# Token phases of a two-layer attention kernel: centring in the weights, statistics by bn_stats, one unrolled pass

**Profile.** How to read it: one execution, slowest core, us unless ns; L and a number is a source line. 1 busy time by engine, 2 the same in 40 slices (tenths; PEclk the granted TensorE clock), 3 DMA queues, 4 the chain that set the end, 5 groups by cost and what they waited for, 6 DMA issues and landing times. The chain is left out here.

```text
span 3174.8 us, 49320 instructions
## 1 busy us (share of the span) xinstructions
PE 2582.3 (81%) x19082; PEld 858.5 (27%) x19082; DVE 2110.2 (66%) x2921; ACT 1568.5 (49%) x2870; POOL 2081.7 (66%) x865
## 2 busy tenths in 40 slices
PE   5478599999999999958686699999999999860256
PEld 1245122222222222224343122222222222240135
DVE  3456677777777777746565677777777777658434
ACT  3455255555555555535464355555555555550012
POOL 0333588888888888834454488887878888740473
PEclk9989799999999999969898799999999999975557
DMA  2758212211311221145454414123222321170237
GB/s 54 157 187 255 60 44 70 59 48 45 84 48 44 69 60 48 44 148 184 141 175 161 102 44 100 44 57 83 62 57 58 86 57 44 44 253 0 63 100 263
DMA packets 242318, 293.61 MB, mean 92 GB/s; under 512 B 65207, under 2 KB 174007, under 8 KB 238759
## 3 DMA queue, kind: packets, MB, share of 16 engines
q1 hardware_dynamic: 199280, 263.27, 30.0%
q0 software_dynamic: 6144, 16.85, 1.7%
q10 hardware_dynamic: 36672, 10.45, 1.4%
HBM read 180.75 MB, written 111.57 MB: 92 GB/s over the span
## 5 line engine op out<-in xcount | busy, mean ns | idle before, releaser
L1386 POOL TENSOR_TENSOR bias<-bias 128x2048 f32<-128x2048 f32 x160 | 725.1, 4532 | 165.9 <-ACT bias L1358 151.7
L1176 DVE TENSOR_REDUCE row_min_kf<-PS 128x1 f32<-128x1024 f32 x532 | 625.8, 1219 | 287.6 <-PE PS L1168 286.1
L832 DVE CUSTOM_DVE_ANT_0 PS<-PS,bias 128x1024 f32<-128x1024 f32 x532 | 645.7, 1245 | 196.2 <-PE PS L820 194.7
L1028 ACT ACTIVATE prob_af<-PS 128x512 f32<-128x512 f32 x1024 | 555.9, 594 | 414.7 <-PE PS L950 414.7
L1358 ACT ACTIVATE bias<-PS 128x512 f32<-128x512 f32 x1024 | 557.0, 596 | 411.4 <-PE PS L1284 411.4
L1056 POOL TENSOR_TENSOR acc_af<-acc_af,prob_af 128x2048 f32<-128x2048 f32 x128 | 581.5, 4543 | 52.3 <-ACT prob_af L1028 38.4
L1284 PE MATMUL PS<-stacks_kf 128*128 128x512 f16 x2048 | 532.1, 382 | 2.8 <-ACTq L85 2.4
L943 PE MATMUL PS<-QS_af,KS_af 128*128 128x512 f16 x1024 | 329.2, 386 | 10.0 <-PEq L85 3.3
L1284 PEld LDWEIGHTS PS<-stacks_kf 128*128 128x128 f16 x2048 | 157.0, 97 | 442.8 <-ACT bias L1358 291.9
L976 PE MATMUL PS<-prob_af,V_af 128*32 128x512 f32 x2048 | 272.7, 605 | 0.3 <-ACT prob_af L1028 0.3
L1304 PE MATMUL PS<-bias,V_kf 128*32 128x512 f32 x2048 | 272.8, 604 | 0.0
(11 more groups left out here) (186 smaller groups left out, 3386.3 us busy)
## 6 DMA issues: line engine op xcount, KB each, us to landing
stacks_kf<-query_key_halves SPq DMA_DIRECT2D x119, 256.0 KB, 7.1
query_key_halves<-stg SPq DMA_DIRECT2D x32, 768.0 KB, 3.8
xin<-in_x SPq DMA_DIRECT2D x38, 512.0 KB, 5.2
query_key_halves<-stg SPq DMA_DIRECT2D x32, 512.0 KB, 7.8
values<-vst SPq DMA_DIRECT2D x32, 512.0 KB, 3.4
KS_af<-query_key_halves SPq DMA_DIRECT2D x51, 256.0 KB, 4.8
QS_af<-query_key_halves SPq DMA_DIRECT2D x51, 256.0 KB, 7.0
oin<-attended_halves SPq DMA_DIRECT2D x18, 512.0 KB, 4.6
```

What stands on the lines that cost most here:

```text
L832: nc.vector.tensor_tensor_reduce(out=max_ps[n % 2], in0=max_ps[n % 2], in1=bias[:, g * HG + j, z:z + N], scale=-1.0, scalar=3.0e38, op0=AL ...
L1028: nc.scalar.activation(prob[:, n % PR, head, :], score_ps[s % 3], ACT.Exp).then_inc(exps, 1)
L1176: nc.vector.tensor_reduce(row_min[:, m:m + 1], max_ps[n % 2], AX.X, ALU.min).then_inc(max_read, 1)
L1386: nc.gpsimd.tensor_tensor(acc[:, u % 2], so_far, prob[:, n % PR], ALU.add).then_inc(acc_ok, 1)
```

**Timings so far.**

| what | value |
|---|---|
| time, median of 3 runs | 3173.16 us (3172.48 to 3180.19) |
| profiled execution, its own time / span of its trace | 3176.59 us / 3174.8 us |
| PE busy | 2582.3 us (81%) |
| DVE busy | 2110.2 us (66%) |
| POOL busy | 2081.7 us (66%) |
| ACT busy | 1568.5 us (49%) |
| granted clock of PE, mean | 0.913 |
| stretch 110 to 320 us (first token phase): PE busy, clock, GB/s | 163.56 us of 210, 0.89, 206 |
| stretch 1390 to 1740 us (second token phase): PE busy, clock, GB/s | 264.44 us of 350, 0.88, 163 |

**Reference program.**

```python
# layer 0: normalise over channels, 8 heads, relative bias, residual
xn = (x - mean(x, 1)) / sqrt(var(x, 1) + EPS) * gamma
q, k, v = split(w_qkv @ xn, 3)
attn = softmax(q.k * scale + bias)          # bias: a small net over relative positions
x = w_out @ (attn.v) + x
# layer 1, on tokens t = x as [B, 1024, 256]
t = t + attention(ln(t), W, b)              # scores (q.k + q.e[i-j]) / sqrt(32), e sinusoidal
t = t + experts(ln(t), gate_weight, experts) # Sinkhorn gates, top-k of tokens per expert
```

**Patch.** The centring (x - mean) becomes a product of the weights with I - 1/C, done once in the setup between the products of the bias net. In the phases the fp32 tokens are transposed on PE, bn_stats and bn_aggr on DVE read them from PSUM, ACT takes the root, DVE the reciprocal, and one fp32 product per 128 tokens broadcasts it; DVE scales the tokens in one instruction and ACT and POOL split them. In the second phase bias and rotation are applied by DVE directly from PSUM; the layer 1 queries and keys carry a factor 16 that the second attention divides out. The loop and the block of first loads are gone: one block with 16 chunks.

```diff
@@ setup
+            def centre_weights(pe, j):
+                _, st, k, cols, _, normed = WJ[j]            # 8 jobs: 6 of 512 columns, 2 of 256
...
+                for k_ in range(KT):
+                    last = nc.tensor.matmul(PS[:, 4 + j % 4, 0:cols.stop - cols.start], cen[:, int(k_ != k), :], st[:, k_, cols],
+                                            start=(k_ == 0), stop=(k_ == KT - 1))
+                last.then_inc(w_mid, 1)
...
                         nc.tensor.matmul(PS[0:rows, n % 4, 0:RC], w_, src[:, c * RC:(c + 1) * RC],
                                          start=True, stop=True).then_inc(net_mm, 1)
+                        if 0 <= n - NR < len(WJ):
+                            centre_weights(pe, n - NR)
...
@@ token_phase
-                order += (var + first + mean + rsd + second + v, a + first + var + second + rsd + mean + v,
-                          var + mean + g_ + rsd)[kind]
+                order += (qk[0:2] + tp + qk[2:] + v[0:1] + bc + v[1:],
+                          qk[0:3] + proj + qk[3:last_qk] + tp + qk[last_qk:] + v[0:1] + bc + v[1:])[kind]
...
-                with nc.Fori(0, B // TB_) as i:
-                    with nc.Block() as block:
+                with nc.Block() as block:
...
+                elif what == "tp":
+                    for t in range(2):
+                        for k in range(KT):
+                            tok = slice((2 * m + t) * P, (2 * m + t + 1) * P)
+                            last = nc.tensor.transpose(ps[:, t * C + k * P:t * C + (k + 1) * P],
+                                                       xin[:, u % XR, k, tok], idf[:])
+                elif what == "bc":
+                    pe.wait_ge(rstd_ok, u + 1)
+                    for t in range(TT):
+                        last = nc.tensor.matmul(ps[:, t * P:(t + 1) * P], rs[:, u % 2, t:t + 1].broadcast_to([P, P]),
+                                                idf[:], start=True, stop=True)
...
@@ DVE
+                elif what == "tp":
...
+                    for t in range(2):
+                        nc.vector.bn_stats(st6[:, u % 2, 2 * m + t, :], bank(name)[:, t * C:(t + 1) * C]).then_inc(bn, 1)
+                    for t in range(2 * m, 2 * m + 2):
+                        dve.wait_ge(bn, TT * u + t + 1)
+                        nc.vector.bn_aggr(mv[:, u % 2, t, :], st6[:, u % 2, t, :]).then_inc(agg, 1)
+                elif what == "bc":
...
+                    nc.vector.tensor_tensor(xn[:, u % 2], xin[:, u % XR], bank(name).unsqueeze(1).broadcast_to(
+                        [P, KT, CH]), ALU.mult).then_inc(scaled, 1)
...
+                    if w == 1:
+                        nc.vector.scalar_tensor_tensor(out=tf[:, s % 2, 1, :], in0=bank(name), scalar=b_,
+                                                       in1=rots[:, 1, tok], op0=ALU.add,
+                                                       op1=ALU.mult).then_inc(turned, 1)
...
@@ POOL
+                def add(s):
+                    pool.wait_ge(turned, 2 * (s + 1))
+                    if s >= 2:
+                        pool.wait_ge(r_low, s - 1)
+                    nc.gpsimd.tensor_tensor(rf[:, s % 2, :], tf[:, s % 2, 0, :], tf[:, s % 2, 1, :],
+                                            ALU.add).then_inc(added, 1)
...
@@ second attention
-                                nc.scalar.activation(prob[:, n % PR, j, :], score_ps[s % 2], ACT.Exp,
-                                                     scale=-1.0).then_inc(exps, 1)
+                                nc.scalar.activation(prob[:, n % PR, j, :], score_ps[s % 2], ACT.Exp,
+                                                     scale=-1.0 / (W1S * W1S)).then_inc(exps, 1)
```

More of the change, by code:

```diff
@@ L121, in build @@
             net_mm, net_act, net_dve = ssem("net_mm"), ssem("net_act"), ssem("net_dve")
-            w_scaled, w_high, w_low = ssem("w_scaled"), ssem("w_high"), ssem("w_low")
+            centring, g_scaled, w_mid, w_high, w_low = (ssem(n) for n in ("centring", "g_scaled", "w_mid", "w_high", "w_low"))
+            cen = es.enter_context(nc.sbuf_tensor("set_centring", [P, 2, P], F32))
+            WJ = []
+            for n, cols in ((2, slice(0, CH)), (2, slice(CH, 2 * CH)), (0, slice(0, CH)), (0, slice(CH, 3 * C))):
+                scale = -QS * W1S if n == 2 and cols.start == 0 else (WS, WS, W1S)[n]
+                for k in range(KT):
+                    WJ.append((WL[n][1], WL[n][2], k, cols, scale, n == 0))
             tab_out, e_out, e_high, e_low, win_out = (ssem(n) for n in ("tab_out", "e_out", "e_high", "e_low", "win_out"))
@@ L162, in _ @@
                 sp.wait_ge(cst_in, 48)
+            def centre_weights(pe, j):
+                _, st, k, cols, _, normed = WJ[j]
+                if j == 0:
+                    pe.wait_ge(w_in, 16 * len(WL))
+                    pe.wait_ge(centring, 2)
+                if j >= 4:
+                    pe.wait_ge(w_low, j - 3)
+                if normed:
+                    pe.wait_ge(g_scaled, KT)
+                for k_ in range(KT):
+                    last = nc.tensor.matmul(PS[:, 4 + j % 4, 0:cols.stop - cols.start], cen[:, int(k_ != k), :], st[:, k_, cols],
+                                            start=(k_ == 0), stop=(k_ == KT - 1))
+                last.then_inc(w_mid, 1)
             @block.tensor
@@ L184, in _ @@
                                              bias=b_).then_inc(net_act, 1)
+                        j = n - NR
+                        if 0 <= j < len(WJ):
+                            wd, _, k, cols, scale, _ = WJ[j]
+                            act.wait_ge(w_mid, j + 1)
+                            nc.scalar.activation(wd[:, 0, k, cols], PS[:, 4 + j % 4, 0:cols.stop - cols.start], ACT.Copy,
+                                                 scale=scale).then_inc(w_high, 1)
                 act.wait_ge(net_act, NETL)
@@ L187, in _ @@
                 act.wait_ge(e_in, 16)
-                nc.scalar.copy(e_p[:, 0, :], e_f).then_inc(e_high, 1)
+                nc.scalar.activation(e_p[:, 0, :], e_f, ACT.Copy, scale=W1S).then_inc(e_high, 1)
                 act.wait_ge(cst_in, 48)
[L190 to L193, removed]
+                act.wait_ge(w_in, 16 * len(WL))
+                nc.scalar.activation(wout_p[:, 0], WL[1][2], ACT.Copy, scale=WS).then_inc(w_high, 1)
                 act.wait_ge(mir_out, 128)
@@ L205, in _ @@
                 nc.gpsimd.memset(ones[:], 1.0 / C)
-                nc.gpsimd.memset(ones_h[:], 1.0 / C)
                 nc.gpsimd.memset(eps[:], EPS)
+                nc.gpsimd.memset(cen[:, 1, :], -1.0 / C).then_inc(centring, 1)
+                pool.wait_ge(cst_in, 48)
+                pool.wait_ge(centring, 1)
+                nc.gpsimd.tensor_tensor(cen[:, 0, :], idf[:], cen[:, 1, :], ALU.add).then_inc(centring, 1)
             @block.vector
@@ L217, in _ @@
                                                        op1=ALU.max).then_inc(net_dve, 1)
+                        if n == NR - 1:
+                            dve.wait_ge(g_in, 16)
+                            dve.wait_ge(w_in, 16 * len(WL))
+                            for k in range(KT):
+                                nc.vector.tensor_scalar(WL[0][2][:, k, :], WL[0][2][:, k, :], gam[:, k:k + 1], None,
+                                                        ALU.mult).then_inc(g_scaled, 1)
+                        j = n - NR
@@ L221, in _ @@
[L221 to L228, removed]
@@ L290, in token_phase @@
[L290 to L294, removed]
@@ L310, in wait_tokens @@
[L310 to L318, removed]
-                order = []
[L322 to L329, removed]
+                sems = [ssem(n) for n in ("full", "res", "bn", "agg", "std", "rstd_ok", "scaled", "high", "low", "q_high",
+                                          "q_low", "turned", "added", "r_high", "r_low", "vals", "rot_in", "bias_in")]
@@ new lines, in token_phase @@
+                (full, res, bn, agg, std, rstd_ok, scaled, high, low, q_high, q_low, turned, added, r_high, r_low, vals,
+                 rot_in, bias_in) = sems
+                loaded, x_stored = ([ssem(f"{n}{i}") for i in range(XR)] for n in ("loaded", "x_stored"))
+                o_loaded = [ssem(f"o_loaded{i}") for i in range(OR)]
+                stored, v_stored = ([ssem(f"{n}{i}") for i in range(2)] for n in ("stored", "v_stored"))
+                sems += loaded + x_stored + o_loaded + stored + v_stored
@@ L330, in token_phase @@
+                order = []
+                for u in range(-2, NCH):
+                    c = u + 2
+                    proj = [("proj", c, m) for m in range(NP)] if c < NCH else []
+                    tp = [("tp", c, m) for m in range(2)] if c < NCH else []
+                    bc = [("bc", c, 0)] if c < NCH else []
+                    qk = [("qk", u, m) for m in range(NQ)] if u >= 0 else []
                     v = [("v", u, m) for m in range(NV)] if u >= 0 else []
```

(169 more changed lines are left out.)

494 lines of the change are left out of this document (109 added, 385 removed).

**Effect.** The kernel after takes 3033.45 us (median of 4 runs, 3032.13 to 3037.55) against 3175.38 us for the kernel before, run beside it. The profiled execution took 3037.55 us, and its trace spans 3035.7 us. The mean granted clock of PE went from 0.913 to 0.919.

The account below looks back on a forecast made before the run. TensorE was taken to carry the token phases, idling where its feeders are late. Terms -28 -30 -35 -12 +16 +6 +13 = -70 us, plus a few for the clock: 3173 - 75 = 3098 us, range 3068 to 3132 us.

Parts of the forecast that it names:

- The wait for 1/std: Second token phase: TensorE waits 51.9 us in all for the rounded 1/std; new order and lighter engines return 35 us.
- The slow stretch behind the wait: Whole kernel: a denser TensorE should hold its clock, a few us beyond the -70 us sum, giving 75 us off.
- The seams: Between the two loop iterations: TensorE idles 28 us in the first phase, about 30 us in the second; unrolling removes both.
- The bias load: First pass: the full bias load, beside stores that already fill the queues, may cost 6 us.
- The first loads: Start of each token phase: loads no longer sit behind a block of their own, 6 us saved in each.
- Dearer statistics on TensorE: Each chunk: fp32 transposes and broadcasts cost about 0.5 us more than the products they replace, 16 us over 32 chunks.
- The forecast's way to a slower kernel: Each of 32 chunks: TensorE waits 3 us for the strictly ordered chain; with dearer setup, 3190 us; chance of slower 0.04.
- The setup: Before the tables: centring adds about 19 us between the small net's products, later weight work shrinks some 6 us; 13 lost.

**Why the prediction was wrong.**

The direction was right, but the gain of 142 us was nearly twice the 75 us forecast, and outside the range. The main cause of the gain is one that the forecast did not name: in the second token phase bias and rotation of the queries no longer go through ACT, POOL, DVE, ACT and DVE. With this part alone in the kernel before, it took 3101.4 us against 3175.2 us, 74 us less; with this part alone taken out of the kernel after, it took 3096.9 us against 3033.5 us, 63 us more. That the 3096.9 us lie next to the forecast of 3098 us is luck: without the new rotation TensorE kept most of the waits that the forecast had given back, and other terms made up for it.

- **The wait for 1/std, 35 us expected back.** This is the step that failed. The forecast saw TensorE wait up to 3.9 us per chunk of the second phase for the rounded 1/std, and held that the new order would cover the chain by two products while DVE, ACT and POOL had less to do. But the chain was not long, it was queued: in one chunk the variance product was done at 1452.4 us, and the root came at 1456.3 us, behind the rounding of the turned query, which waited for DVE and POOL. With only the broadcast moved behind the value products, the kernel before stayed where it was (ratio 1.0014, 1.0004 to 1.0023). With the new order and the new statistics but the old rotation, 13 steady chunks took 256.9 us, against 263.0 us in the kernel before with only its loop unrolled: 6 us came back, and TensorE was still idle for 44.0 us (51.7 us with only the unrolling). With the new rotation as well they took 202.7 us, 7.9 us of them idle. So the wait did come back, 44 us in these chunks, but by a part of the change that the forecast did not price.
- **The slow stretch behind the wait, "a few" us expected.** This is the term of the second phase that was mis-sized most. In one chunk of the kernel before the wait of 3.85 us was followed by 4.2 us at a mean granted clock of 0.59; the steady chunks went from 0.90 to 1.00. With the new rotation in the kernel before, the products of a chunk took 14.7 us at a granted clock of 1.00 without a gap; 13 of them make 191 us, where the 13 chunks with only the loop unrolled kept TensorE busy for 211.4 us. The lower clock thus cost 20 us in these chunks, and the forecast had put 5 us for the whole kernel into its sum. It belongs to the same cause. The Trainium skill, "TensorE: Matmul & The Clock Gate", Part 1, describes the engine as throttled unless it has been active, at 1.2 or 2.4 GHz. The token phase agrees, with its 0.59 after the wait and 1.00 without one; the bias net of the setup does not, as it kept TensorE busy for 40.2 us and ran at half rate to its end.
- **The seams (the gaps between the two loop iterations), 28 and 30 us expected back.** Unrolling alone gave 25.7 us. In the second phase it took 23 us off the trace, so 30 us was somewhat high. In the first phase the forecast took all 28 us between the last values and the next products for loss, but statistics ran in part of them; eight chunks and the seam took 103.4 us where eight steady chunks take 80 us, so the seam cost 23 us. Only 3.7 us were gained, as four chunks beside the bias load became 18 us longer.
- **The bias load, 6 us lost.** Under-sized, and this is where the seam of the first phase went. In one pass the whole bias load falls into four chunks beside the stores; ACT waits for staging buffers, and in the kernel after three chunks take 15.5, 17.5 and 11.2 us instead of 9.6 us, 15 us more. With the load in sixteen pieces, the kernel after got 13 us faster.
- **The first loads, 6 us each.** Under-sized: in the first phase, from the first load to the first query product, it took 35.5 us before and 17.3 us after; in the second, from the first load to the third reciprocal, 58.1 us before and 38.3 us after. The shorter chain and one chunk less of lead count here too. How that splits was not tried.
- **Dearer statistics on TensorE, 0.5 us a chunk.** Right in sign for the second phase: the chunk is 14.7 us with the old statistics and the new rotation, and 15.6 us after, 0.9 us more (about 14 us over the phase). Of this TensorE's work is 0.3 us (15.0 us busy a chunk after), and 0.6 us is the wait for the new reciprocal. In the first phase the chunk fell from 10.0 to 9.6 us. The forecast's way to a slower kernel, a wait of 3 us for the new chain in each chunk, did not come: the wait was 0.6 us.
- **The setup, 13 us lost.** Wrong in sign: the first token load is issued at 91.8 us instead of 93.8 us. The centring was priced at 19 us of products, and nothing else among the products was thought to change; but the small products of the net ran twice as fast once the centring products stood among them (0.39 instead of 0.75 us per instruction). The net ended some 5 us later, not 19 us, and the weight work behind it shrank by 6.6 us, as forecast. With the centring behind the net the net kept 0.75 us to its end, and the kernel took 8 us more.

Parts do not add up exactly. Rotation (74 us) and unrolling (26 us), each alone in the kernel before, make 100 of the 142 us. The rest was taken from the traces, not tried part by part: the shorter start of both phases (18 and 20 us, as above), the end of the second (from the last reciprocal to the first product of attention 2, 58.7 us before and 50.3 us after), 7 us from the chunk of the first phase and 2 us in the setup, less the 14 us of the dearer statistics. Some of the start and end may belong to the rotation already, and the new statistics were run neither alone nor with only the new rotation.

In the same chunk of the kernel before, DVE's cast of four numbers per partition took 1.03 us and the subtraction 1.18 us, and both ended with a POOL multiplication that overlapped them; elsewhere in this kernel they take as little as 0.17 and 0.16 us. The Trainium skill, "SBUF — State Buffer", section "SBUF: two separate sides", states that certain DVE instructions and GpSimd share a pair of ports that one of them locks for its whole instruction. The two durations agree with it. By them the wait was some 1.9 us longer (an estimate: 1.03 + 1.18 us, less 0.17 + 0.16 us), and no run here separates it from the rest of the rotation.

**What to carry to other kernels.**

When an engine waits for a short chain, look in each engine's queue at what stands ahead of the chain's links, and for what that waits. If the thing ahead is a round trip through other engines, moving the consumer later may change nothing (0.1% slower here), while removing the round trip gave 74 us. And when such a wait is priced, price the slow clock behind it as well: here 20 us beside 44 us of waiting in 13 chunks. Reading an operand from PSUM in the instruction that needs it (add bias, multiply, in one) took ACT's fp32 copies and POOL's multiplications out of the way, at 0.74 us instead of 0.68 us for an instruction of DVE.

When a loop is unrolled, ask what else was spread by the loop: here a load that had come in two parts came at once, and took back most of what the seam had cost, until it was cut into sixteen pieces.

**What was not expected of the hardware.**

The granted clock of the records did not show the slow setup. The windows view gives 1.00 for the net alone, in the kernel before:

```profile
5.80:46.00 40.20, 40.20 (x54) 9.96 (x54) 10.99 (x18) 16.20 (x26) 0.00 (x0) 1.00 0.18 60
```

and 1.00 for the net with the centring between its products, in the kernel after:

```profile
24.50:50.70 26.20, 26.20 (x63) 7.81 (x62) 9.88 (x16) 14.29 (x24) 0.00 (x0) 1.00 0.00 0
```

The first holds 54 instructions in 40.2 us, the second 63, nearly half of them centring, in 26.2 us. The fp32 instructions of the net, of 441 columns with 2 or 64 rows of operands, took 0.75 us each although TensorE was busy without a gap; once the first job of instructions with 128 rows (3.78 us for four, where the next took 1.98 us) and one more step of the net were through, they took 0.39 us, and stayed so to the end of the net, 7.7 us after the last wide one. So TensorE can be busy at a recorded clock of 1.00 and still work at half its rate; to see it, compare the durations of one form of instruction in two places. Whether it was the clock that the record missed or something else in the engine, no row here says. The Trainium skill, "TensorE: Matmul & The Clock Gate", "Seeing it yourself", warns that the recorded clock events on trn2 have been seen to be unreliable; the factor of 1.9 at an unchanged 1.00 agrees with that warning.
